# Attention over single tiles, in groups of eight, instead of blocks of four tiles

### What is the reference?

```
h = features @ W_layer.T + b_layer
a1 = (h @ w_a1.T + b_a1)[:, 0]
a2 = (h @ w_a2.T + b_a2)[:, 0]
v = jax.nn.leaky_relu(a1[row] + a2[col], negative_slope=LEAKY_SLOPE)
m = jax.ops.segment_max(v, row, num_segments=n)
ev = jnp.exp(v - m[row])
s = jax.ops.segment_sum(ev, row, num_segments=n)
att = ev / s[row]
out = jax.ops.segment_sum(att[:, None] * h[col], row, num_segments=n)
```

### What was edited?

The cut of the attention goes from supertiles of four tiles to single tiles, padded to a multiple of 40: 880 tiles in place of 1024. Eight tiles are a group. Masks are now 0 or 1 in bf16 and one VectorE instruction makes eight of them; they are multiplied with a diagonal of the low number. Each tile has its own maximum, and a scan over the eight tiles of a group carries it on within a block. In place of exponentials over all 128 lanes and of transposing them, TensorE fetches for each edge its node's a1 and shift (`each`), the exponent is taken for 128 x 8 edges, and ScalarE turns mask and weight into the left operand of the sum (`aim`). The denominator is a 257th column of the product. The preceding step that loads the records also lays out each tile's block, a1 and restart marks. The attention's code is new; its old code, shown above, is left out of the diff.

```diff
     return Cut(g, k, steps * un, steps * un * g, steps * un * g + 2, un, steps)
-CUT_A = cut(4, 8)
+CUT_A = cut(1, 40)
 CUT_B = cut(1, 22)
 HB = 64
 MB = HB + NB
...
+    for q in range(CUT_A.NT // 4):
+        s = q % ring
+        if q >= ring:
+            pool.wait_ge(s_out, (q - ring + 1) * 4)
+            pool.sem_inc(s_pass, 1)
+        for j in range(4):
+            pool.indirect_dma_start(
+                out=rows[:, s * 4 + j, :], out_offset=None, in_=table,
+                in_offset=bass.IndirectOffsetOnAxis(ap=records[:, q * 4 + j, 0:1], axis=0)).then_inc(s_rows[s], 16)
...
+            def spread(i, n, h):
+                g = i * BODY + n
+                b, s = n % RING, n % RING * 2 + h
+                wait(pe, s_hotT, g * 2 + (h - 1))
+                pe.wait_ge(s_miss, g + 1)
+                pe.wait_ge(s_rows[s], (i * (BODY // RING) + (n // RING + 1)) * 64)
+                for j in range(4):
+                    k = h * 4 + j
+                    nc.tensor.matmul(ps_a[h][:, j, :], miss[b][:, k, :], low[:], start=True, stop=False)
+                    a2 = rows[:, s * 4 + j, D + 1:D + 2].to_broadcast([P, P])
+                    ins = nc.tensor.matmul(ps_a[h][:, j, :], a2, m.ident[:], start=False, stop=True)
+                ins.then_inc(s_bc, 1)
+            def weigh(i, n, h):
+                s = n % RING * 2 + h
+                for j in range(4):
+                    t = (i * BODY + n) * GT8 + (h * 4 + j)
+                    pe.wait_ge(s_hot_w, t + 1)
+                    wait(pe, s_acc, t - 3)
+                    nc.tensor.matmul(ps_o[j][:], hot_w[j][:], rows[:, s * 4 + j, 0:D + 1], start=True, stop=True)\
+                        .then_inc(s_out, 1)
+            def each(i, n):
+                g = i * BODY + n
+                pe.wait_ge(s_hotT, g * 2 + 2)
+                pe.wait_ge(s_negm, g + 1)
+                wait(pe, s_arg, g)
+                for j in range(GT8):
+                    ins = nc.tensor.matmul(ps_e[:, j, :], hotT[j // 4][:, j % 4 * P:(j % 4 + 1) * P],
+                                           both[:, :, bass.ds(g * GT8 + (j + 1), 1)], start=True, stop=True)
+                ins.then_inc(s_each, 1)
...
+                for n in range(BODY):
+                    before = (i, n - 1) if n else (i - 1, BODY - 1)
+                    for h in range(2):
+                        spread(i, n, h)
+                        if not (first and n == 0):
+                            weigh(*before, h)
+                    each(i, n)
...
+            def aim(i, n, h):
+                g = i * BODY + n
+                act.wait_ge(s_minus, g + 1)
+                for j in range(4):
+                    k = h * 4 + j
+                    t = g * GT8 + k
+                    wait(act, s_out, t - 3)
+                    nc.scalar.activation(hot_w[j][:], miss[n % RING][:, k, :], ACT.Identity, scale=minus[n % 2][:, k:k + 1],
+                                         bias=weight[n % 2][:, k:k + 1]).then_inc(s_hot_w, 1)
+            def keep(i, n, h):
+                g = i * BODY + n
+                act.wait_ge(s_max, g * 2 + (h + 1))
+                wait(act, s_each, g)
+                nc.scalar.activation(hotT[h][:], ps_a[h][:].rearrange("p j e -> p (j e)"), ACT.Copy, scale=-1.0 / LOW, bias=1.0)\
+                    .then_inc(s_hotT, 1)
+            def exponents(i, n):
+                g, b = i * BODY + n, n % 2
+                act.wait_ge(s_dm, g + 1)
+                wait(act, s_acc, (g - 1) * GT8)
+                nc.scalar.activation(scale[b][:], dm[b][:], ACT.Exp).then_inc(s_scale, 1)
+                act.wait_ge(s_arg, g + 1)
+                nc.scalar.activation(weight[b][:], arg[b][:], ACT.Exp).then_inc(s_weight, 1)
+                act.wait_ge(s_weight, g + 1)
+                nc.scalar.activation(minus[b][:], weight[b][:], ACT.Copy, scale=-1.0).then_inc(s_minus, 1)
+            def body(i, first):
+                for n in range(BODY):
+                    before = (i, n - 1) if n else (i - 1, BODY - 1)
+                    for h in range(2):
+                        if not (first and n == 0):
+                            aim(*before, h)
+                        keep(i, n, h)
+                    exponents(i, n)
...
+            def mark(i, n):
+                g = i * BODY + n
+                wait(dve, s_hot_w, (g - (RING - 1)) * GT8)
+                keys = key[:, bass.ds(g * GT8, GT8)].unsqueeze(2).to_broadcast([P, GT8, P])
+                v.tensor_tensor(miss[n % RING][:], lanes[:].unsqueeze(1).to_broadcast([P, GT8, P]), keys, ALU.not_equal)\
+                    .then_inc(s_miss, 1)
+            def highest(i, n, h):
+                g = i * BODY + n
+                dve.wait_ge(s_bc, g * 2 + (h + 1))
+                v.tensor_reduce(cmax[n % 2][:, h * 4:(h + 1) * 4], ps_a[h][:], AX.X, ALU.max).then_inc(s_max, 1)
+            def shift(i, n):
+                g, b = i * BODY + n, n % 2
+                at = bass.ds(g * GT8, GT8)
+                negm, earlier = both[:, 1, bass.ds(g * GT8 + 1, GT8)], both[:, 1, at]
+                dve.wait_ge(s_max, g * 2 + 2)
+                ch.link(v.tensor_tensor_scan(top[b][:], m.restart[:, at], cmax[b][:], top[1 - b][:, GT8 - 1:GT8], ALU.add, ALU.max))
+                ch.link(v.scalar_tensor_tensor(tn[:], top[b][:], -1.0, both[:, 0, bass.ds(g * GT8 + 1, GT8)], ALU.mult, ALU.add))
+                v.scalar_tensor_tensor(negm, tn[:], SLOPE, tn[:], ALU.mult, ALU.min).then_inc(s_negm, 1)
+                dve.wait_ge(s_negm, g + 1)
+                wait(dve, s_scale, g - 1)
+                ch.link(v.tensor_tensor(dm[b][:], negm, earlier, ALU.subtract))
+                v.tensor_scalar_min(dm[b][:], dm[b][:], 0.0).then_inc(s_dm, 1)
+            def exponent(i, n):
+                g, b = i * BODY + n, n % 2
+                s = n % RING * GT8
+                dve.wait_ge(s_each, g + 1)
+                ch.link(v.tensor_tensor(z[:], rows[:, s:s + GT8, D + 1], ps_e[:, :, 0], ALU.subtract))
+                ch.link(v.scalar_tensor_tensor(lk[:], z[:], SLOPE, z[:], ALU.mult, ALU.max))
+                wait(dve, s_weight, g - 1)
+                ch.link(v.tensor_tensor(arg[b][:], lk[:], ps_e[:, :, 1], ALU.add))
+                ch.link(v.tensor_scalar_min(arg[b][:], arg[b][:], 0.0))
+                dve.sem_inc(s_arg, 1)
+            def add(i, n, h):
+                dve.wait_ge(s_scale, i * BODY + (n + 1))
+                for j in range(4):
+                    k = h * 4 + j
+                    t = (i * BODY + n) * GT8 + k
+                    b = dve.value_load(m.etab_a[0:1, bass.ds(t, 1)], min_val=0, max_val=NB - 1)
+                    dve.wait_ge(s_out, t + 1)
+                    wait(dve, s_acc, t)
+                    acc = m.acc_all[:, bass.ds(b * AW, D + 1)]
+                    v.scalar_tensor_tensor(acc, acc, scale[n % 2][:, k:k + 1], ps_o[j][:], ALU.mult, ALU.add).then_inc(s_acc, 1)
...
+                for n in range(BODY):
+                    before = (i, n - 1) if n else (i - 1, BODY - 1)
+                    highest(i, n, 0)
+                    if not (first and n == 0):
+                        add(*before, 0)
+                    highest(i, n, 1)
+                    shift(i, n)
+                    if not (first and n == 0):
+                        add(*before, 1)
+                    exponent(i, n)
+                    mark(*((i, n + 2) if n + 2 < BODY else (i + 1, n + 2 - BODY)))
...
+            @block.tensor
+            def _(pe):
+                nc.tensor.transpose(ps_turned[0:TL, :], m.a1n[:], m.ident[:]).then_inc(s_turned, 1)
+                pe.wait_ge(s_row, 1)
+                for part in parts:
+                    ins = nc.tensor.matmul(ps_table[:, part], m.ones_f[0:1, :], row[0:1, part], start=True, stop=True)
+                ins.then_inc(s_table, 1)
+                pe.wait_ge(s_row, 2)
+                for part in parts:
+                    ins = nc.tensor.matmul(ps_a1[:, part], turned[0:TL, :], of_block[0:TL, part], start=True, stop=True)
+                ins.then_inc(s_a1, 1)
             @block.vector
             def _(dve):
                 v = nc.vector
                 line = Chain(dve, s_line)
+                v.tensor_copy(row[:], m.etab_a[:]).then_inc(s_row, 1)
                 line.link(v.tensor_single_scalar(high[:], m.planes[1][:], 8, ALU.arith_shift_right))
                 line.link(v.scalar_tensor_tensor(full[:], high[:], float(1 << BIT), m.planes[0][:], ALU.mult, ALU.add))
                 line.link(v.tensor_single_scalar(high[:], m.planes[1][:], 255, ALU.bitwise_and))
+                dve.wait_ge(s_turned, 1)
+                line.step(v.tensor_copy(turned[0:TL, :], ps_turned[0:TL, :]))
+                line.step(v.memset(m.both[:], 0.0))
+                line.step(v.memset(m.restart[:], 0.0))
+                dve.wait_ge(s_table, 1)
+                line.link(v.tensor_copy(table[:], ps_table[:, 0:NT]))
```

(155 more changed lines are left out.)

### What did one profiled run look like?

The page is one execution under the profiler, slowest core; times in us unless marked ns, Lnnn a source line. Parts: engine busy times, 40 slices in busy tenths (PEclk is TensorE's granted clock), DMA queues, the critical chain, the costliest instruction groups (busy, mean ns, idle before and its releaser), DMA issues. The chain is left out here.

```text
span 6738.1 us, 108063 instructions
## 1 busy us (share of the span) xinstructions
PE 4895.4 (73%) x22434; PEld 3348.4 (50%) x22435; DVE 3367.3 (50%) x10508; ACT 1501.9 (22%) x3455; POOL 4343.6 (64%) x4476
## 2 busy tenths in 40 slices
PE   5678877777776409999516888887788787833992
PEld 3453266666665409999413333333433333323992
DVE  7687666666665811111025555554555555463115
ACT  0005634444443105555200000000000000001551
POOL 5777477777776567777765777777377777702003
PEclk7759989999998559999756566666765666555996
DMA  4100044444446331111033333334333333442113
GB/s 147 36 1 1 7 104 105 107 106 105 107 106 89 115 112 37 37 37 37 19 107 108 105 105 104 104 105 101 99 105 104 105 105 105 102 128 78 36 36 123
DMA packets 312125, 569.27 MB, mean 84 GB/s; under 512 B 102616, under 2 KB 207410, under 8 KB 310592
## 3 DMA queue, kind: packets, MB, share of 16 engines
q0 software_dynamic: 192496, 409.66, 24.0%
q1 hardware_dynamic: 96048, 136.12, 5.9%
q10 hardware_dynamic: 23328, 21.24, 0.9%
HBM read 469.64 MB, written 97.06 MB: 84 GB/s over the span
## 5 line engine op out<-in xcount | busy, mean ns | idle before, releaser
L518 POOL DMA_INDIRECT all_big<-table,all_big x2784 | 2677.2, 962 | 1043.6 <-issue 846.2
L746 PE MATMUL conv_ps_o<-all_big 128*128 128x256 f32 x3520 | 1802.6, 624 | 444.4 <-DMA all_big<-table,all_big 206.4
L746 PEld LDWEIGHTS conv_ps_o<-all_big 128*128 128x128 f32 x3520 | 808.3, 282 | 1438.1 <-DVE all_big L757 1132.9
L766 DVE TENSOR_TENSOR all_big<-all_big,conv_ps_o 128x256 f32 x1760 | 741.4, 421 | 1095.8 <-PE conv_ps_o L746 992.2
L192 POOL DMA_INDIRECT list_b<-first_place_b x831 | 802.4, 966 | 303.3 <-issue 261.0
L192 POOL DMA_INDIRECT list_a<-all_big x545 | 554.2, 1017 | 216.5 <-issue 171.1
L588 PE MATMUL att_ps_o<-all_big 128*128 128x256 f32 x2048 | 534.2, 408 | 42.6 <-DVE all_denom L642 41.2
L757 DVE TENSOR_SCALAR all_big<-all_lane_row,all_big 128x128 f32<-128x128 f32 x1760 | 526.4, 299 | 14.3 <-issue 14.2
L1188 POOL DMA_INDIRECT all_big<-results,all_out_gather x150 | 161.3, 1076 | 523.6 <-PEq L1885 437.7
L588 PEld LDWEIGHTS att_ps_o<-all_big 128*128 128x128 f32 x2048 | 403.3, 208 | 98.3 <-DVE all_denom L642 45.0
L602 PE MATMUL att_ps_a<-all_ident_h,all_big 128*128 128x128 bf16 x1024 | 232.4, 227 | 264.4 <-DMA all_big<-table,all_big 234.3
(11 more groups left out here) (301 smaller groups left out, 6429.8 us busy)
## 6 DMA issues: line engine op xcount, KB each, us to landing
all_big<-table,all_big POOLq DMA_INDIRECT x2784, 2.7
slots<-pre_zeros SPq DMA_DIRECT2D x1, 13568.0 KB
ea_x<-slots SPq DMA_DIRECT2D x106, 128.0 KB
results<-ea_y ACTq DMA_DIRECT2D x106, 128.0 KB
list_b<-first_place_b POOLq DMA_INDIRECT x831, 3.2
table<-all_big SPq DMA_DIRECT2D x50, 256.0 KB
list_a<-all_big POOLq DMA_INDIRECT x545
all_big<-in_e0w SPq DMA_DIRECT2D x1, 8192.0 KB
```

Of the source, the lines that this page charges most:

```text
L518: pool.indirect_dma_start(out=rows[s][:, j, :], out_offset=None, in_=table, in_offset=bass.IndirectOffsetOnAxis(ap=records[:, u * G + j, 0 ...
L746: ins = nc.tensor.matmul(ps_o[p][:], onehot[p][:, j, :], rows[s][:, j, :], start=j == 0, stop=j == G - 1)
L766: v.tensor_tensor(acc, acc, ps_o[s % 2][:], ALU.add).then_inc(s_acc, 1)
```

### What were the times without the change?

| what | value |
|---|---|
| median of three runs | 6735.09 us |
| the profiled execution's own time | 6739.8 us |
| its span | 6738.1 us |
| TensorE matmul busy | 4895.4 us (73%) |
| VectorE busy | 3367.3 us (50%) |
| ScalarE busy | 1501.9 us (22%) |
| GpSimd busy | 4343.6 us (64%) |
| indirect gathers (attention and both convolutions) | 2784 |

### Faster or slower?

Change in run time: +2.8%.

The changed kernel took 6922.85 us (median of four, 6916.89 to 6925.76) against 6734.87 us before: a ratio of 1.0276, 95% interval [1.0258, 1.0294], 188 us slower. The forecast was 6610 us, with a range of 6550 to 6690 us.

The account below looks back on a forecast made before the run. GpSimd's gathers were taken to bound the attention; 110 groups at 10.7 us, 1177 against 1311 us, save 134 us, less 10 us of layout work, net about 125 us: 6610 us, range 6550 to 6690 us.

Parts of the forecast that it names:

- Gathers as the old limit, and the 185 us that fewer of them save: Attention on GpSimd: gathers bound it at 1.28 us each, so 144 fewer of 1024 remove 185 us.
- the price of an add on VectorE: VectorE in the attention: 0.48 us per add plus 0.15 us for block number and wait, 5.0 us per eight.
- the forecast's sum for VectorE: VectorE per group of eight tiles: maxima 1.4, adds 5.0, mask 1.1, small instructions 2.2, together 9.7 us.
- The idea that the three engines come out nearly level: Attention, per group: gathers 10.3, VectorE 9.7, TensorE 8 to 9 us; handing work round a ring makes it about 10.7 us.
- TensorE at 8 to 9 us per group: TensorE in the attention: 7.9 us per eight tiles before; lost transposes and added small products about cancel.
- the forecast gain: Whole kernel: 134 us less in the attention, 10 us more layout work, net about 125 us faster.
- The way to the other side that was named, the exposed chain through maximum, scan, small products, exponent and mask: Attention: once-per-group chain not hidden behind the neighbouring group; 13 us per group, kernel about 6865 us; chance of slower 0.11.
- The 10 us for the new layout work before the attention: Before the attention: a dozen short dependent instructions added, an estimated 10 us, exposed.

### Why was the prediction wrong?

**The main cause.** VectorE's instruction queue became the limit of the attention. Each of the 880 adds needs the number of its block in a register, and getting it took the queue 0.99 us from add to add, twice the add's own 0.48 us. With the loads left out (then every sum goes to the first block's columns) the kernel took 6720.14 us, 203 us less than the changed kernel and a little less than the kernel before. A second limit stood close behind, TensorE's clock, so both were also taken away together. In each group TensorE idles some 3.3 us until its new weights come, and its granted clock in that gap and behind it is 0.50. With products that nobody reads put into that gap, the kernel took 6907.81 us with the loads and 6534.23 us without them: 374 us, 0.42 us per tile; between 1000 and 1900 us a group of eight took 13.8 against 10.1 us. (There were 12 such products with the loads and 6 without, as the gap is shorter there.) With each number loaded twice the kernel took 7370.43 us, 448 us more than the change.

**Gathers as the old limit, and the 185 us that fewer of them save: right.** With the loads gone and the gap filled, 197.4 of GpSimd's 222.5 us of idle time were its own issue, and the kernel was 201 us faster than before.

**The step that failed: the price of an add on VectorE.** The forecast took 0.48 us for the add and 0.15 us for its block number and wait, because one add of the kernel before stood 0.15 us behind a maximum. That was the wrong place to read it. The maximum ran 0.68 us, and the queue loaded the next number meanwhile; from the start of the maximum to the start of the add it had been 0.83 us all the same. An add behind an add hides only 0.48 us. The measured idle time ahead of an add was 291.8 us for 516, 0.57 us each, so eight adds take 8.4 us and not 5.0; without the loads that idle time was 0.20 us. Put into the forecast's sum for VectorE, the 8.4 us make it 13.1 us per group in place of 9.7, and VectorE the slowest of the three engines; 13.9 us were measured. The mean over the adds of the kernel before, 61.8 us of idle time for 175 of them, 0.35 us each, would still have been too small: every one stood behind a maximum, 153 of the gaps are under 0.3 us, and 22 longer waits make half of the sum.

**The idea that the three engines come out nearly level: wrong with the loads, and too kind without.** The forecast carried TensorE at 8 to 9 us per group at the old clock of 0.95. The change lowered it to 0.75: TensorE was busy 125.05 us for 98 tiles, 10.2 us per group. That cost little as long as the queue was slower: with the gap filled by products that nobody reads the clock rose to 0.87 and the kernel took 15 us less, a difference that isn't clear of noise (ratios to the kernel before of 1.0254 [1.0237, 1.0272] and 1.0276 [1.0258, 1.0294]). Without the loads the low clock was the next limit: 6720.14 us, and 6534.23 us with the gap filled. So neither of the two alone gives the forecast gain; leaving out the loads alone brings the kernel to 0.2% under the time before.

**The way to the other side that was named, the exposed chain through maximum, scan, small products, exponent and mask: right in size, wrong in cause.** It was priced at 13 us per group, and 13.9 came. But when the exponent was moved ahead of four adds, ScalarE's wait for it halved from 320.8 to 155.6 us (between 1000 and 1900 us) and the time stayed, 6910.11 us. That the forecast's price for this chain lay near the measured group was luck.

**The 10 us for the new layout work before the attention: right in sign, and about 6.5 us.** From the first VectorE instruction of the step that loads the records to the first of the attention it took 8.5 us before and 15.0 us after (834.28 to 842.75 us, 818.03 to 833.05 us). What the forecast left out is that the steps ahead of it ended 16 us sooner, so the first gather began at 833.8 us, 9.6 us earlier than before. The scatter of the edge list had its last record start at 762.9 us where it was 776.1, and the placement behind it works on 880 positions and not 1024 (a VectorE instruction of it took 0.45 us where it was 0.49). That these shorter steps gave the 16 us is what the two traces suggest; no run separated it.

**What stays open.** Which part of the 0.99 us is the load and which the loop's address arithmetic wasn't separated by a run. Behind the loop, where the tile's number is a constant, the last adds came 0.83 us apart in the trace. The kernels that leave out the number also give the add a fixed address, so loads and address arithmetic went together.

### What carries over to other kernels?

Count the register loads and address instructions per engine instruction as queue time: here 0.83 to 0.99 us from one instruction to the next whose address is loaded, and an instruction of 0.68 us in front hides more of that than one of 0.48 us. Cutting work into smaller tiles multiplies exactly these. Price them from start to start, or from a place where two such instructions follow each other; the idle time behind a long instruction shows only the part that it doesn't hide. When two limits lie close together, take them away one by one and then together before judging either: here leaving out the loads was worth 203 us, filling TensorE's gap 15 us, which isn't clear of noise, and both 389 us.

### What did the runs show of the hardware that was not expected?

TensorE's clock fell right behind a stretch in which the profile shows it busy. In the kernel without block numbers, in steps of 0.75 us (PE, PEld, DVE, ACT, POOL, clock, DMA share, GB/s):

```profile
1501.50:1502.25 0.75, 0.75 (x9) 0.75 (x9) 0.65 (x2) 0.00 (x0) 0.47 (x1) 1.00 0.26 51
1502.25:1503.00 0.75, 0.75 (x10) 0.73 (x9) 0.65 (x3) 0.00 (x0) 0.48 (x1) 1.00 0.44 135
1503.00:1503.75 0.75, 0.75 (x7) 0.57 (x5) 0.65 (x5) 0.00 (x0) 0.72 (x1) 0.94 0.45 96
1503.75:1504.50 0.75, 0.02 (x1) 0.00 (x0) 0.46 (x2) 0.41 (x2) 0.45 (x2) 0.50 0.22 85
```

The busy steps hold the small products of two columns and then the broadcasts. The profile models where a product ends, so how busy the array was in the small ones isn't known: their records start 0.11 us apart and are 0.25 us long. In the kernel before, whose products are 128 and 256 columns wide, TensorE idled about as long between 1501.7 and 1503.4 us, and the clock stayed; behind a second such gap it fell there too, from 1510 us on and with TensorE busy (last line):

```profile
1501.50:1502.25 0.75, 0.17 (x2) 0.00 (x0) 0.64 (x6) 0.54 (x1) 0.45 (x2) 1.00 0.16 39
1502.25:1503.00 0.75, 0.00 (x0) 0.00 (x0) 0.62 (x3) 0.05 (x1) 0.52 (x1) 1.00 0.52 158
1503.00:1503.75 0.75, 0.29 (x3) 0.32 (x4) 0.45 (x2) 0.42 (x2) 0.68 (x1) 1.00 0.44 101
...
1510.50:1511.25 0.75, 0.75 (x4) 0.66 (x3) 0.00 (x0) 0.00 (x0) 0.45 (x2) 0.50 0.59 101
```

The Trainium skill, "TensorE: Matmul & The Clock Gate", section "Part 1: The HAM clock gate (the "warmup" mystery)", has two levels, 1.2 and 2.4 GHz, set by how busy the array has lately been. The trace agrees on the two levels, 0.50 and 1.00. That the new attention gets the lower one so much more often was not expected: between 1179 and 1348 us the mean granted clock is 0.95 in the kernel before, 0.75 in the changed kernel, 0.78 in the kernel without block numbers, and 0.98 in that one with its gap filled. That the small products are the cause wasn't tested.
